# Cross-attention scores: full-height products with eight heads of keys on a block diagonal, in place of pairs of half-height products

**Profile.** The page is one execution under the profiler, slowest core; times in us unless marked ns, Lnnn a source line. Parts: engine busy times, 40 slices in busy tenths (PEclk is TensorE's granted clock), DMA queues, the critical chain, the costliest instruction groups (busy, mean ns, idle before and its releaser), DMA issues. The chain is left out here.

```text
span 2140.7 us, 32938 instructions
## 1 busy us (share of the span) xinstructions
PE 1793.4 (84%) x10296; PEld 1344.0 (63%) x10297; DVE 1032.2 (48%) x2922; ACT 785.9 (37%) x1874; POOL 587.7 (27%) x906
## 2 busy tenths in 40 slices
PE   2778989898898998989989889886642999999995
PEld 2657767686686876867768677664531555555553
DVE  2246646565565655656556666553322223332231
ACT  1233625436254363543634536233110323223331
POOL 2121331423414234142341323312202222222221
PEclk9779969999899998999989999886655999999998
DMA  4101111111101111011110111000007222222224
GB/s 122 19 13 23 21 25 18 24 30 22 29 17 24 33 24 24 17 24 36 21 24 17 25 37 19 15 6 15 16 8 275 40 42 40 41 40 40 42 41 99
DMA packets 187400, 77.18 MB, mean 36 GB/s; under 512 B 151024, under 2 KB 181952, under 8 KB 185568
## 3 DMA queue, kind: packets, MB, share of 16 engines
q1 hardware_dynamic: 163120, 47.91, 9.9%
q0 software_dynamic: 13872, 19.16, 5.2%
q10 hardware_dynamic: 10368, 9.59, 1.7%
HBM read 49.06 MB, written 31.75 MB: 38 GB/s over the span
## 5 line engine op out<-in xcount | busy, mean ns | idle before, releaser
L1362 PE MATMUL gu<-w,hT 128*128 x576 | 268.2, 609 | 31.9 <-ACT hT L1398 30.9
L1362 PEld LDWEIGHTS gu<-w,hT 128*128 128x128 f32 x576 | 104.3, 191 | 153.4 <-issue 153.4
L1489 DVE SCALAR_TENSOR_TENSOR gated<-th,gu 128x512 f32<-128x512 f32 x72 | 49.5, 688 | 275.5 <-ACT th L1408 275.5
L383 POOL TENSOR_TENSOR s_C<-s_C,small_C 128x616 f32<-128x616 f32 x64 | 77.9, 1216 | 374.5 <-DVE small_C L1029 374.5
L735 PE MATMUL ps<-vmain_C,pT_C 128*128 128x34 f32 x1024 | 139.3, 283 | 22.0 <-ACT pT_C L515 21.9
L735 PEld LDWEIGHTS ps<-vmain_C,pT_C 128*128 128x128 f32 x1024 | 134.5, 203 | 33.3 <-ACT pT_C L515 30.3
L218 POOL TENSOR_TENSOR small_C<-tab 128x1 f32<-128x1 f32 x80 | 15.4, 192 | 497.6 <-DVE small_C L952 321.1
L720 PE MATMUL ps<-kbd_C,qT_C 64*128 64x308 f32 x512 | 120.9, 560 | 23.0 <-ACT qT_C L495 16.6
L1373 PEld LDWEIGHTS psY<-w,innerT 128*128 128x128 f32 x576 | 109.4, 190 | 46.1 <-issue 35.0
L1373 PE MATMUL psY<-w,innerT 128*128 x576 | 136.2, 379 | 0.8 <-ACT innerT L1405 0.8
L1328 POOL DMA_INDIRECT sum_scratch<-y,to x72 | 112.1, 1558 | 34.4 <-issue 34.4
(11 more groups left out here) (254 smaller groups left out, 3969.3 us busy)
## 6 DMA issues: line engine op xcount, KB each, us to landing
hin<-sorted_rows ACTq DMA_DIRECT2D x72, 130.0 KB, 2.1
w<-in_w SPq DMA_DIRECT2D x8, 1024.0 KB, 7.4
vw_A<-v_scratch SPq DMA_DIRECT2D x256, 22.0 KB, 2.1
w<-in_proj SPq DMA_DIRECT2D x4, 1024.0 KB, 8.1
x_A<-in_x SPq DMA_DIRECT2D x16, 256.0 KB
v_scratch<-v_A SPq DMA_DIRECT2D x16, 256.0 KB, 2.1
sum_scratch<-x_out_C SPq DMA_DIRECT2D x16, 256.0 KB, 2.2
w<-in_w SPq DMA_DIRECT2D x8, 512.0 KB, 8.5
```

The lines of the kernel that those rows point to most:

```text
L383: pool.tensor_tensor(t["s"][:, u % 2], t["s"][:, u % 2], mx.unsqueeze(2).broadcast_to([P, HH, SC]), ALU.subtract).then_inc(s["shift_p"], 1)
L1362: last = pe.matmul(gu[:, q, g], hT[:, q, k], w13[:, bass.ds(e, 1), k, g * FF:(g + 1) * FF].rearrange("p o n -> p (o n)"), start=(k == 0), ...
```

**Old kernel.**

- median of 3 runs: 2141.34 us (2139.28 to 2143.75)
- the profiled execution's own time: 2142.47 us
- its span, mean granted TensorE clock: 2140.7 us, 0.868
- TensorE (PE) busy, weight loads (PEld) busy: 1793.4 us (84%), 1344.0 us (63%)
- VectorE, ScalarE, GpSimd busy: 1032.2, 785.9, 587.7 us
- score products (L720), 512 records: 120.9 us busy, 560 ns mean of one
- transposes of h of the cross streams (L607), idle before them: 86.2 us, all of it for ScalarE's h
- kbd products (L368), 64 on GpSimd: 697 to 717 ns each
- first and last score product: 84.0 us and 1567.3 us

**Computes.**

```python
H, hd = 16, 16                                   # 16 heads of 16
qp = q @ Wq + bq; kp = k @ Wk + bk; vp = v @ Wv + bv
qh = qp.reshape(Bq, Lq, H, hd).transpose(0, 2, 1, 3)
kh = kp.reshape(Bk, Lk, H, hd).transpose(0, 2, 1, 3)
vh = vp.reshape(Bk, Lk, H, hd).transpose(0, 2, 1, 3)
scores = jnp.einsum('bhqd,bhkd->bhqk', qh, kh) / math.sqrt(hd)
...
attn = jax.nn.softmax(scores, axis=-1)
x = jnp.einsum('bhqk,bhkd->bhqd', attn, vh)
```

**Change tried.**

`kbd` holds eight heads on its block diagonal over all 128 partitions (twice as wide as before, with the mask of eight heads, `hm8`) in place of four heads in each half of the partitions. A score product contracts over 128 partitions and gives the scores of four heads, where before it contracted over 64. There are as many products as before, of the same 308 columns and into the same PSUM banks. To make room in SBUF, stream A's `oT` takes the place of its `hT`.

```diff
@@ BUFFERS
             "A": (...
-                  ("pT", [P, NU, WIN]), ("oT", [P, KD, S]), ("x_out", [P, TB, D]), ("small", [P, 160])),
+                  ("pT", [P, NU, WIN]), ("x_out", [P, TB, D]), ("small", [P, 160])),
             "C": (...
-                  ("kbd", [P, KD, HG, SC]), ...
+                  ("kbd", [P, KD, HH, SC]), ...
         tA, tC0, tL, tC1 = (T[n] for n in STREAMS)
+        tA["oT"] = tA["hT"]
@@ GpSimd, stage_cross
                     for half in range(KD):
-                        pool.tensor_tensor(t["kbd"][:, half], t["ck"][:, half].unsqueeze(1).broadcast_to([P, HG, SC]),
-                                           table("hm4").unsqueeze(2).broadcast_to([P, HG, SC]), ALU.mult).then_inc(s["kbd"], 1)
+                        pool.tensor_tensor(t["kbd"][:, half], t["ck"][:, half].unsqueeze(1).broadcast_to([P, HH, SC]),
+                                           table("hm8").unsqueeze(2).broadcast_to([P, HH, SC]), ALU.mult).then_inc(s["kbd"], 1)
@@ TensorE, scores(u)
                         for g in range(2):
-                            rows = slice(g * 64, (g + 1) * 64)
-                            last = pe.matmul(t["ps"][:, g, 0:HG * SC], t["qT"][rows, half, tile * P:(tile + 1) * P],
-                                             t["kbd"][rows, half], start=True, stop=True)
+                            last = pe.matmul(t["ps"][:, g, 0:HG * SC], t["qT"][:, half, tile * P:(tile + 1) * P],
+                                             t["kbd"][:, half, g * HG:(g + 1) * HG], start=True, stop=True)
```

More of the change, by code:

```diff
@@ L169, in build_layers @@
                   ("qbd", [P, KD, NW, HG, WIN]), ("v", [P, TB, D]), ("vw", [P, NW, D]), ("s", [P, NU, WIN]),
-                  ("pT", [P, NU, WIN]), ("oT", [P, KD, S]), ("x_out", [P, TB, D]), ("small", [P, 160])),
+                  ("pT", [P, NU, WIN]), ("x_out", [P, TB, D]), ("small", [P, 160])),
             "C": (("h", [P, TB, D]), ("hT", [P, KD, S]), ("qT", [P, KD, S]), ("crep", [P, KD, P + TAIL]), ("ck", [P, KD, SC]),
-                  ("kbd", [P, KD, HG, SC]), ("vmain", [P, NPAIR, 2, DV]), ("vtail", [P, 2, NP4, DV]), ("s", [P, 2, HH, SC]),
+                  ("kbd", [P, KD, HH, SC]), ("vmain", [P, NPAIR, 2, DV]), ("vtail", [P, 2, NP4, DV]), ("s", [P, 2, HH, SC]),
                   ("rest", [P, 2, NP4, REST]), ("pT", [P, (NP4 + 1) * P]), ("o", [P, TB, D]), ("oT", [P, KD, S]), ("x_out", [P, TB, D]),
```

**Forecast.** TensorE was taken to bound the layer part; 4.2 us of longer score products plus 1.1 us of GpSimd wait made 5.3 us an iteration, times 16 at most 85 us, trimmed to 80 us: 2221 us, range 2190 to 2248.

**Effect.** Run time stayed within half a per cent, up by 0.31%.

The change made the kernel slightly slower: 2148.65 us (median of 20 runs, 2135.18 to 2154.33) against 2141.81 us (20 runs, 2132.69 to 2145.36), a ratio of 1.0031 with a 95% interval of 1.0017 to 1.0045. I had predicted 2221 us. The profiled execution spans 2152.2 us, with a mean granted clock of 0.890 for 0.868.

What follows compares the result with a forecast made beforehand.

Steps and rivals of the forecast that it cites:

- 4.2 us an iteration for the longer score products: TensorE's score products: six units at full clock gain 0.41 us each, two in the slow stretch 0.87 us each.
- 1.1 us for a longer wait: GpSimd's wider kbd pair before the rstd of C1: TensorE's idle grows by about 1.1 us an iteration.
- the way out: Half clock around score products: full-height ones bring the clock back, saving 6 us an iteration, about 2130 us; faster 0.03.
- the slow stretch begins after an idle gap: Half-clock stretch of an iteration: it begins before any score product, so the clock's earlier return was given little.
- 0.41 us more each at the full clock: Score unit on TensorE: four full-height records take about 1.20 us by columns, against 0.79 us for overlapping half-height ones.
- The wider key products of GpSimd: GpSimd's two kbd products, from 308 to 616 columns: a pair goes from 1.36 us to about 2.44 us.

**Why the prediction was wrong.**

**The main cause.** I expected the full-height products to cost 80 us, and the measured cost is 6.8 us (ratio 1.0031, interval 1.0017 to 1.0045). The reason is TensorE's clock. In the middle of the layer part, where one pass of the pipeline (an iteration) follows another, it was granted at 0.93 in place of 0.88, and an iteration spent 11.4 us at half clock (1.2 GHz) in place of 20.5 us. That this comes from the new score products was shown by changing only them: with full-height products and GpSimd's work as before the kernel took 2112.9 us at a clock of 0.902. With half-height products that could not overlap, and so took about as long, it took 2278.6 us at 0.841.

**The step that failed.** The forecast added 4.2 us an iteration for the longer score products and 1.1 us for a longer wait. It took the slow stretches of the kernel before as given: six score units (128 queries by 8 heads each) at the full clock and two at half. The forecast did name the way out, that full-height products could bring the clock back sooner. But it gave this little chance, on the argument that the slow stretch begins after an idle gap, before any score product. That argument is about how the stretch begins; after the change that stretch was often shorter (10.2 us before, 6.8 us in the iteration that was looked at), and a second one of 10.2 us, in which TensorE was fully busy, was missing or short in most iterations. The Trainium skill, "TensorE: Matmul & The Clock Gate", Part 1, says that a hardware monitor sets the clock by how busy TensorE has lately been. By that rule a stretch of full busy time should run fast; this case's trace shows one at 0.50 with TensorE busy for the whole of it, so the busy time in a profile does not tell which clock is granted.

The 4.2 us themselves were too much as well. They were worked out from how long the units last, 0.41 us more each at the full clock. But a unit overlaps what follows it, and from start to start it cost 0.22 us more (1.11 us over five units). The clock is the larger of the two errors: by estimate 4.6 us an iteration (half of the 9.1 us), against 2.4 us (4.2 less 8 x 0.22).

**What was right.** Two half-height products on different rows overlap, and full-height ones don't: a unit takes 1.20 to 1.30 us at the full clock for 0.79 us, and 1.20 us was worked out. The Trainium skill, in the same page's Part 3, says that products on distinct row groups run concurrently; the trace agrees. With the two forced onto the same rows the unit took 1.30 us. The wider key products of GpSimd took 2.41 us a pair for 1.36 us, and TensorE's wait for the normalised input of the second cross-attention grew from 4.0 to 5.0 us.

**The sum with the clock in it.** In an iteration the eight units add about 8 x 0.22 = 1.8 us, the wait for the normalised input adds 1.1 us, and a new wait for the eviction of scores adds 0.4 us (3.6 us over eight waits between 400 and 1300 us, none before). 9.1 us less at half clock give back about half, 4.6 us, which makes -1.3 us. Measured was -0.7 us, from 88.8 to 88.1 us, so this is rough: the time in which TensorE waits is not halved by the clock. The middle of the kernel got no slower, and it is its ends that did. In the profiled pair the nine middle iterations took 6.4 us less, but filling the pipeline up to them took 4.0 us more (479.2 for 475.2 us; one early iteration had 44.4 us at half clock for 17.1 us). Its drain took some 10 us more: the clock is low there with either kernel, and the eight last units took 18.1 us for 10.0 us.

**The two parts against each other.** The change is a gain and a loss in one. The products alone gave -29.6 us against the kernel before, timed beside them at 2142.5 us (ratio 0.9874). The wide keys alone, under half-height products, gave +22.3 us (2164.8 us, ratio 1.0115). Multiplied, the two ratios give 0.9988, with some 0.5% of uncertainty either way, and the change gave 1.0031; whether the two parts simply add is not settled. Both show in the half-clock time of an iteration: the wide keys raised it from 20.5 to 23.9 us under half-height products, and from 6.8 to 11.4 us under full-height ones. Most of the loss is the place of the wide keys in GpSimd's order: with them moved behind the small operations that the wait hangs on, the kernel took 2110.5 us, with GpSimd just as busy. Whether any of it is left there is open. The same move without the change gave 2124.2 us. So with the wait out of the way the change looks like a gain, of some 8 us by the ratios to the kernel before; but the two ratios, 0.9872 and 0.9908, have intervals that overlap (0.9848 to 0.9896, 0.9873 to 0.9943), and this is not settled.

**What stays open.** How the height of the score products acts on the clock. It is not the number of multiplications: with full height and half the columns, so as many rows times columns as before and 0.79 us a unit, the kernel took 2063.3 us at a clock of 0.901. The means went with the height in all eight kernels: 20.5 us or more of an iteration at half clock in the four with half-height products, 11.4 us or less in the four with full-height ones. But the score products didn't act on the spot. The second slow stretch began some 13 us after the last of them, behind work that is the same in both kernels, and the first one ended before the next of them began. And the same work had 13.7 to 34.1 us at half clock from one iteration to the next in the kernel with the wide keys alone. So a rival for the way in which it works stands: the new lengths may put the iteration elsewhere against the clock's changes. The half-height kernels had mean iterations of 88.8, 89.6, 91.0 and 98.5 us, and the middle of none ran above 0.88, which speaks against it; but alignment was never varied alone, so it isn't ruled out. The sharing out of the ends' cost rests on one profile of each kernel. The reuse of one buffer for another in the first self-attention was never tried alone.

**What to carry to other kernels.**

Before pricing a change of TensorE's products, look at the granted clock by stretch: half-clock time is itself a cost that the change can move, and 1 us less of it was worth about 0.5 us here. Two half-height products that overlap look twice as fast in a timeline, but in a kernel whose clock falls now and then, full-height ones can pay for their length. And when a change adds work to an engine with much idle time, look at what stands right behind that work in its order: 1.1 us ahead of a small operation that TensorE waits for cost 22 us over the kernel with the old products, and moving the whole work behind that operation took 38 us off the changed kernel. A unit's cost is read from start to start, not from its own duration: 0.22 us and not 0.41 us here.

**What the runs showed of the hardware.**

- The granted clock can be 0.50 while TensorE is busy for the whole stretch: 720 to 728 us of the kernel before. It fell some 2.5 us after a wait of 0.85 us, among the linear attention's products, some of which have 64 rows, and stayed at 0.50 while full-height ones of 256 columns ran (3.76 us for eight records from 724.59 us, for 1.99 us at the full clock).
- Half-height products that follow each other on the same rows went with more time at half clock than overlapping ones: 32.6 us in an iteration against 20.5 us, and a kernel 6.1% slower for units that are 0.5 us longer.
- The iterations fall into a repeating pattern, in which the half-clock time is the same each time (6.8 us with the full-height products alone) or cycles (13.7, 34.1 and 23.9 us with the wide keys alone). One kernel had iterations of 86.8 and 95.9 us side by side by that.
